# Triangle attention stage rebuilt: two score passes on 32-row tiles, maximum read from PSUM, exponential at the copy, tiles turned by head half

## The diff under test

The change rewrites the triangle stage up to the output projection.

- Transposes, keys and queries are issued interleaved by chunk, and queries are no longer masked. VectorE copies the turned tokens to the upper 64 partitions; keys are made from the lower copy, queries from the upper.
- The score of one j is two matmuls with 32 rows (four pairs' channels of one head half) and 64 columns, instead of one with 128 rows and 128 columns. Two values of j and two head halves take the four row groups; the two head halves of one j write one PSUM bank, the two values of j write different banks.
- All scores are computed twice. In the first pass VectorE keeps a running maximum of each 128 x 448 block straight from PSUM. The negative maximum is split into two bfloat16 pieces. In the second pass TensorE first adds these pieces to each bank by two bfloat16 matmuls with the identity and then accumulates the scores; ScalarE takes the exponential as it copies the bank to SBUF. VectorE adds up the exponentials beside it.
- One reciprocal of a 128 x 224 tile replaces the four of 128 x 784; 14 matmuls a pair with a picking matrix spread it, and ScalarE copies the result.
- Turning is done by 64 x 64 tiles, 16 matmuls for 8 values of l, and copied out 448 elements a partition at a time; for the first pair VectorE takes every second copy. Units of the loop are now ordered by the half of the head's 8 channels, not by head; each is still 1,792 elements a partition and 32 matmuls, now all of 16 columns.

The diff, cut to its core (of the lines taken away none is shown; they are in the listing above):

```diff
+        PREP = [("T", 0), ("T", 1)]
+        for c in range(NC):
+            PREP += [("K", c), ("Q", c)] + [("T", c + 2)] * (c + 2 < NC)
+        FIRST_V = len(PREP)
+        PREP += [("V", c) for c in range(NC)]
+        PREP_BY = {"T": lambda c: "act", "K": lambda c: K_BY[c], "Q": lambda c: "act" if K_BY[c] == "dve" else "dve", "V": lambda c: "act"}
...
+        def s_bank(t, b):
+            return S_BANKS[2 * (t % 2) + b]
+        def keys_of(t, b):
+            return slice(4 * t + b, 4 * t + b + 3, 2)
...
+                    w, r = (wk, 0) if what == "K" else (wq, C)
+                    mm = pe.matmul(pt[:, 0:CH], w[r:r + C, :], xT[r:r + C, c * CH:(c + 1) * CH], start=True, stop=True)
+                if what == "V":
...
+                        for v in range(2):
+                            x_j = shifted(xT[C * v:C * v + C, :], n_ * W, [[1, JP]]) if v == 0 else shifted(xT[C * v:C * v + C, :], n_, [[W, JP]])
+                            mm = pe.matmul(pt[64 * v:64 * v + JP, m * C:(m + 1) * C], x_j, wv[C * v:C * v + C, 0:C], start=True, stop=True)
                 mm.then_inc(prep_mm, 1)
...
+            def score_tiles(t, alone):
+                for step in range(2):
+                    for b in range(2):
+                        for s in range(2):
+                            j, r = 4 * t + 2 * step + b, 32 * (2 * b + s)
+                            mm = pe.matmul(ps[64 * s:64 * s + JP, s_bank(t, b), step * HW:(step + 1) * HW].rearrange("p (h l) -> p h l", l=W),
+                                           shifted(qT[r:r + 32, :], j, [[W, JP]]), km[r:r + 32, :, j * W:(j + 1) * W], start=alone, stop=alone or step == 1)
+                return mm
...
+            for t in range(GROUPS):
+                if t >= 2:
+                    pe.wait_ge(max_out, 2 * (t - 1))
+                score_tiles(t, True).then_inc(max_mm, 1)
+                if t % 2:
+                    prepare(FIRST_V + t // 2)
+            pe.wait_ge(less_ready, 1)
+            for t in range(GROUPS):
+                if t >= 2:
+                    pe.wait_ge(exp_done, 2 * (t - 1))
+                for b in range(2):
+                    for n in range(PIECES):
+                        pe.matmul(ps[:, s_bank(t, b), 0:2 * HW].rearrange("p (j x) -> p j x", j=2), ident_b[:, :],
+                                  less[:, n, :].unsqueeze(1).broadcast_to([P, 2, HW]), start=(n == 0), stop=False)
+                score_tiles(t, False).then_inc(s_mm, 1)
...
+            def transposes(p, tls):
+                if p == 0:
+                    pe.wait_ge(exp_done, 2 * GROUPS)
+                ring = len(FIRST_T_BANKS) if p == 0 else 2
+                for tl in tls:
+                    if tl >= ring:
+                        e = turned_by(p, tl - ring)
+                        pe.wait_ge(t_by[e], taken_turns(p, tl - ring, e))
+                    for m in range(TL):
+                        for r in (0, 64):
+                            mm = pe.matmul(ps[r:r + JP, t_bank(p, tl), m * H:(m + 1) * H], shifted(S[r:r + JP, slot(p), 0, :], TL * tl + m, [[W, JP]]), ident[r:r + JP, r:r + H], start=True, stop=True)
                     mm.then_inc(t_mm, 1)
...
             emptied(len(PREP) - 1)
             for p in range(HH):
                 if p == 0:
...
+                all_turned(p)
                 if p >= 2:
                     pe.wait_ge(pair_done, p - 1)
                 for u in range(UNITS):
...
+                    dh, ub = u // NU, u % NU
                     if ub == 0:
...
+                        pe.wait_ge(v1s_done, 2 * p + dh + 1)
+                    if u == NU:
+                        pe.wait_ge(rec_ready, 1)
+                        if p:
+                            pe.wait_ge(rsum_done, p)
+                        for ii in range(IIS):
+                            mm = pe.matmul(ps[:, 6 + ii // 7, (ii % 7) * W:(ii % 7 + 1) * W], pick[:, GR * ii:GR * ii + GR, :, :, :].rearrange("p g x s d -> p (g x s d)"),
+                                           rec[:, slot(p) * W:(slot(p) + 1) * W], start=True, stop=True)
+                        mm.then_inc(pick_mm, 1)
                     if u >= NU and p + 1 < HH:
...
+                        transposes(p + 1, [ub])
                     buf = (p * UNITS + u) % WB
                     pe.wait_ge(dve_unit, p * UNITS + u + 1)
                     for r in range(2):
                         ii = 2 * ub + r
...
+                        for d in range(DH):
                             for g in range(GR):
...
+                                at = DK + dh * V1S + ((GR * ii + g) * DH + d) * PITCH - (DH * dh + d)
+                                mm = pe.matmul(ps[32 * g:32 * g + 2 * DK, 2 + 2 * (p % 2) + ii // 7, (ii % 7) * W:(ii % 7 + 1) * W],
+                                               v1s_[:, at:at + 2 * DK], wv_[:, buf, GR * r + g, d, :], start=(dh == 0 and ii % 7 == 0 and d == 0), stop=(dh == 1 and ii % 7 == 6 and d == DH - 1))
...
+                    engine.activation(xT[0:C, cols].rearrange("p (r w) -> p r w", w=W), pt[0:C, :].rearrange("p (r w) -> p r w", w=ROW)[:, :, 0:W], ACT.Copy).then_inc(prep_act, 1)
+                if what == "T" and e == "dve":
+                    engine.wait_ge(prep_act, prepared(n)[1])
+                    engine.tensor_copy(xT[C:2 * C, cols], xT[0:C, cols]).then_inc(x_twice, 1)
                 if what in "KQ" and PREP_BY[what](c) == e:
...
+                    if what == "K":
...
+        def turns_out(engine, e, p, tl):
+            engine.wait_ge(t_mm, p * NTL + tl + 1)
+            plain_copy(engine, e, E[:, p % 2, :, TL * tl:TL * tl + TL], ps[:, t_bank(p, tl), 0:TL * H].rearrange("p (l i) -> p i l", l=TL)).then_inc(t_by[e], 1)
...
+            def values_out(c):
+                n = PREP_AT["V", c]
                 act.wait_ge(prep_mm, n + 1)
...
+                pt = ps[:, PREP_BANKS[n % len(PREP_BANKS)], :]
+                for s in range(2):
+                    rows, cs = slice(64 * s, 64 * s + 64), slice(HH * DK * s, HH * DK * (s + 1))
+                    act.activation(v1p[rows, 8 * c:8 * c + 8, :], pt[0:64, :].rearrange("p (i c) -> p i c", c=C)[:, :, cs], ACT.Copy)
+                    ins = act.activation(v2s[rows, :, :, 8 * c:8 * c + 8].rearrange("p h d l -> p (h d) l"), pt[64:128, :].rearrange("p (l c) -> p c l", c=C)[:, cs, :], ACT.Copy)
+                ins.then_inc(prep_act, 1)
             for c in range(NC):
...
+                                   ps[:, s_bank(t, b), 0:2 * HW].rearrange("p (j h l) -> p j h l", j=2, h=HH), ACT.Exp).then_inc(exp_done, 1)
             act.wait_ge(v1s_cleared, 1)
             for p in range(HH):
...
+                for tl in range(NTL):
+                    if turned_by(p, tl) == "act":
+                        turns_out(act, "act", p, tl)
+                for dh in range(2):
+                    if p:
+                        act.wait_ge(dve_used, (p - 1) * UNITS + (dh + 1) * NU)
+                    for s in range(2):
+                        rows = slice(64 * s, 64 * s + 64)
+                        ins = act.activation(shifted(v1s[dh][rows, :], s * DK, [[DH * PITCH, H], [PITCH, DH]]), v1p[rows, :, p * DK + DH * dh:p * DK + DH * dh + DH], ACT.Copy)
                     ins.then_inc(v1s_done, 1)
...
+                act.wait_ge(pick_mm, p + 1)
+                act.activation(rsum[p].rearrange("p (f n) -> p f n", f=2), ps[:, 6:8, 0:HC], ACT.Copy).then_inc(rsum_done, 1)
             for n in range(4):
                 hf, gp = n // 2, n % 2
...
         def weighted(engine, p, u, buf):
...
+            dh, ub = u // NU, u % NU
+            e = E[:, p % 2, UI * ub:UI * ub + UI, :].unsqueeze(2).broadcast_to([P, UI, DH, W])
+            v = v2s[:, p, DH * dh:DH * dh + DH, :].unsqueeze(1).broadcast_to([P, UI, DH, W])
             return engine.tensor_tensor(wv_[:, buf, :, :, :], e, v, ALU.mult)
...
+            def maxima():
+                for t in range(GROUPS):
+                    dve.wait_ge(max_mm, t + 1)
+                    for b in range(2):
+                        n, src = 2 * t + b, ps[:, s_bank(t, b), 0:2 * HW].rearrange("p (j x) -> p j x", j=2)
+                        if n == 0:
+                            dve.tensor_copy(mx[:, :, :], src).then_inc(max_out, 1)
+                            continue
+                        dve.wait_ge(max_out, n)
+                        dve.tensor_tensor(mx[:, :, :], src, mx[:, :, :], ALU.max).then_inc(max_out, 1)
+                dve.wait_ge(max_out, 2 * GROUPS)
+                dve.tensor_tensor(mx[:, 0, :], mx[:, 0, :], mx[:, 1, :], ALU.max).then_inc(max_step, 1)
+                dve.wait_ge(max_step, 1)
+                dve.tensor_scalar(less[:, 0, :], mx[:, 0, :], -1.0, None, ALU.mult).then_inc(max_step, 1)
+                dve.wait_ge(max_step, 2)
+                dve.scalar_tensor_tensor(less[:, 1, :], mx[:, 0, :], -1.0, less[:, 0, :], ALU.mult, ALU.subtract).then_inc(less_ready, 1)
+            def add_up():
+                for n in range(2 * GROUPS):
```

(158 more changed lines are left out.)

98 lines of the change are left out of this document (21 added, 77 removed).

## The program it belongs to

```python
q = (x @ Wq).reshape(B, N, N, H, dk)      # k, v1, v2 likewise; N = 56, H = dk = 8
scores = jnp.einsum('bijhd,bjlhd->bijlh', q, k) / jnp.sqrt(jnp.float32(dk))
att = jax.nn.softmax(scores, axis=2)
out = jnp.einsum('bijlh,bijhd,bjlhd->bilhd', att, v1, v2)
attn_out = out.reshape(B, N, N, D) @ Wo
h = layer_norm(x + attn_out, g_agg, be_agg)
h = layer_norm(jax.nn.relu(h @ W1 + b1) @ W2 + b2 + h, g_out, be_out)
```

## Baseline

| | before |
|---|---|
| time, median of 3 runs | 939.37 us (938.84 to 941.86) |
| the profiled execution: time | 940.0 us |
| the profiled execution: span of the slowest core | 938.1 us |
| TensorE matmul busy | 722.4 us (77%) |
| VectorE busy | 618.9 us (66%) |
| ScalarE busy | 346.9 us (37%) |
| GpSimd busy | 87.7 us (9%) |
| mean granted clock of TensorE on this core | 0.884 |

### One profiled run, no edit

How to read it: one execution, slowest core, us unless ns; L and a number is a source line. 1 busy time by engine, 2 the same in 40 slices (tenths; PEclk the granted TensorE clock), 3 DMA queues, 4 the chain that set the end, 5 groups by cost and what they waited for, 6 DMA issues and landing times. The chain is left out here.

```text
span 938.1 us, 18260 instructions; the slowest of 8 cores (933.3 to 938.1 us)
## 1 busy us (share of the span) xinstructions
PE 722.4 (77%) x7906; PEld 398.3 (42%) x7906; DVE 618.9 (66%) x893; ACT 346.9 (37%) x648; POOL 87.7 (9%) x67
## 2 busy tenths in 40 slices
PE   4899999999988987756685573787885777885277
PEld 2443333333335975545564242433333423333256
DVE  4946666666436466999989457487567387567624
ACT  2233333343436366434230353515622315621112
POOL 5200000000010100000010000004004014002200
PEclk9769999999989999878787776999999799997559
DMA  2200000000000000000000000000000000000001
GB/s 62 67 0 1 1 1 1 1 1 1 1 0 1 1 2 3 3 4 2 4 4 3 1 0 1 1 0 1 1 1 0 1 1 0 1 1 0 1 2 37
DMA packets 14690, 4.99 MB, mean 5 GB/s; under 512 B 13011, under 2 KB 14611, under 8 KB 14611
## 3 DMA queue, kind: packets, MB, share of 16 engines
q1 hardware_dynamic: 13869, 3.73, 1.7%
q10 hardware_dynamic: 742, 0.09, 0.1%
HBM read 3.02 MB, written 0.80 MB: 4 GB/s over the span
## 5 line engine op out<-in xcount | busy, mean ns | idle before, releaser
L339 DVE TENSOR_REDUCE nl_part<-nl_banks 112x1 f32<-112x448 f32 x196 | 116.4, 620 | 57.6 <-PE nl_banks L185 56.1
L294 ACT ACTIVATE nl_probs<-nl_banks 128x896 f32<-128x896 f32 (+1 forms) x91 | 80.8, 888 | 131.8 <-PE nl_banks L212 131.8
L606 PE MATMUL tri_banks<-tri_area,tri_values 128*16 128x56 f32 (+1 forms) x3584 | 67.1, 239 | 52.4 <-DVE tri_area L780 51.8
L780 DVE TENSOR_TENSOR tri_area<-tri_area,tri_v2s 128x1792 f32<-128x1792 f32 x42 | 82.2, 2020 | 17.9 <-ACT tri_area L721 17.9
L225 PE MATMUL nl_banks<-nl_probs,nl_g 128*33 128x448 f32 (+1 forms) x350 | 87.6, 561 | 0.0
L606 PEld LDWEIGHTS tri_banks<-tri_area,tri_values 128*16 128x16 f32 (+1 forms) x3584 | 56.9, 107 | 63.9 <-DVE tri_area L780 46.3
L185 PE MATMUL nl_banks<-nl_phi_high,nl_theta_high 128*112 128x448 bf16 x196 | 72.9, 398 | 12.4 <-DVE nl_part L339 10.2
L1110 PE MATMUL gat_banks<-gat_gather,nodes 128*64 128x98 f32 (+1 forms) x448 | 46.2, 358 | 29.6 <-PEq L440 15.4
L211 PE MATMUL nl_banks<-nl_theta_high,nl_phi_high 128*128 128x448 bf16 (+1 forms) x175 | 63.1, 361 | 1.0 <-ACT nl_theta_low L277 0.9
L185 PEld LDWEIGHTS nl_banks<-nl_phi_high,nl_theta_high 128*112 128x112 bf16 x196 | 24.6, 134 | 91.2 <-DVE nl_part L339 65.0
L212 PE MATMUL nl_banks<-nl_theta_low,nl_phi_low 67*128 67x448 bf16 (+1 forms) x175 | 63.0, 360 | 0.0
(11 more groups left out here) (233 smaller groups left out, 1230.8 us busy)
## 6 DMA issues: line engine op xcount, KB each, us to landing
out_dram<-fft_Y SPq DMA_DIRECT2D x8, 98.0 KB
nl_x_in<-in_x_dram SPq DMA_DIRECT2D x1, 448.0 KB
nl_x_in<-in_x_dram SPq DMA_DIRECT2D x1, 432.0 KB
gat_wvp<-in_graph_wvp_dram SPq DMA_DIRECT2D x2, 192.0 KB
gat_wqk<-in_graph_wqk_dram SPq DMA_DIRECT2D x1, 256.0 KB
fft_tab<-in_dft_dram SPq DMA_DIRECT2D x1, 146.0 KB, 3.5
tri_wo<-in_L_conv_Wo_dram SPq DMA_DIRECT2D x8, 8.0 KB
gat_rows<-in_L_conv_g_dram SPq DMA_DIRECT2D x4, 32.0 KB
```

Of the source, the lines that this page charges most:

```text
L294: act.activation(probs[0:rows, n % 2, 0:m, :], ps[0:rows, at_:at_ + m, 0:NQ], ACT.Exp).then_inc(probs_ready, 1)
L339: dve.tensor_reduce(part[:, t, kc:kc + 1], bank[0:TT, 0:NQ], AX.X, ALU.max).then_inc(dve_out, 1)
L606: mm = pe.matmul(ps[32 * g:32 * g + m, 2 + 2 * (p % 2) + ii // 7, (ii % 7) * W:(ii % 7 + 1) * W], v1s[s][:, GR * ii + g, q, :], wv_[:, buf ...
L780: return engine.tensor_tensor(wv_[:, buf, :, :, :], e, v, ALU.mult)
```

## On the chip

| | before | after |
|---|---|---|
| time, median of 6 runs each | 939.11 us (935.98 to 941.86) | 947.34 us (942.86 to 948.25) |
| the profiled execution: time | 940.0 us | 948.13 us |
| the profiled execution: span of the slowest core | 938.1 us | 946.1 us |
| TensorE matmul busy | 722.4 us | 755.5 us |
| VectorE busy | 618.9 us | 595.3 us |

What follows compares the result with a forecast made beforehand. VectorE was taken to set the loop's pace: about 124 us, 32 us less, with the loop starting about 8 us earlier. That is 40 us off 939.4, so 899 us, range 882 to 920, with 0.90 for faster.

Steps and rivals of the forecast that it cites:

- the loop over head pairs: Loop over head pairs: VectorE sets the pace; about 124 us instead of 155.8 us, 32 us less.
- 117 us of products and outputs: Loop over head pairs, VectorE: 56 products at 2.02 us each and four outputs of 0.97 us.
- 2 us of small steps: Loop, VectorE: what stays once maxima, subtractions and large reciprocals are taken out, about 2 us.
- 5 us for waits: Loop: allowance because TensorE also turns the next pair's tiles in a pair's second half and spreads the reciprocals.
- 1.2 + 1 us a unit, and the spreading: Second half of a pair, TensorE: 1.2 us for a unit's 32 matmuls, about 1 us turning, plus spreading reciprocals.
- turning 8 values: Second half of a pair, TensorE: turning the next pair's tiles adds about another 1 us a unit.
- the start: Ahead of the loop: both score passes, first pair's turning, v1 buffer clearing and preparation; loop starts about 8 us earlier.
- The first score pass: Ahead of the loop: goes at VectorE's pace, 28 maxima of about 0.65 us each, some 19 us.
- Preparation: Ahead of the loop: preparation some 4 us shorter.
- The second pass: Second score pass, ahead of the loop: bfloat16 matmuls added to each group, about 25 us on TensorE.
- the 32-row score tiles run one after another: Strongest way to a slower end: 224 score matmuls at about 0.4 us, 90 us; about 955 us; slower had 0.08.
- the 35 us counted for them: Score matmuls, TensorE: 224 counted at 35 us, resting on the four row groups working side by side.

## Review

### Why the prediction was wrong

The forecast was 899 us, 40 us less than before; 947 us was measured, 8 us more. Its sum was missed by 25 us in the loop over head pairs and by 22 us ahead of it.

**The main cause: in the second half of each pair TensorE, not VectorE, sets the pace.** The forecast took VectorE as the pace of the whole loop: 117 us of products and outputs, 2 us of small steps, 5 us for waits, 124 us. The part on VectorE was right: maxima, subtractions and large reciprocals left the loop, and the products kept their 2.02 us. But the change turns the next pair's seven tiles behind the middle of a pair, after 14 matmuls that spread the reciprocals. There TensorE was busy for 20.00 of 20 us and VectorE for 9.7 us; products started 2.94 us apart, and VectorE then stood 6.4 us at the pair's end. The waits ahead of products came to 33.9 us, nearly all of them inside the loop. With the same turning spread over units 1 to 12 of the pair, no matmul shorter, the kernel took 929.9 us instead of 947.3 us, which is faster than before: with this work in another place alone, the change is a gain. The mistake was to compare the two engines by their sums over a pair and to cover the rest by 5 us. In the half that holds all the turning, even the forecast's own numbers (1.2 + 1 us a unit, and the spreading) were above VectorE's 2 us.

**The term that was mis-sized: turning 8 values was taken as about 1 us and took 2.09 us.** That 1 us is what the old form takes (1.14 us for eight 128 x 128 transposes). The new form does 16 float32 matmuls, recorded as 32 with as many weight loads, each of 64 columns that lie 56 elements apart. In the trace the old form starts a record about every 110 ns, eight for 8 values; the new one starts two records together about every 118 ns, sixteen times. With the columns stored next to each other and nothing else altered in the turning, the same 32 records took 1.14 us, and the kernel 934.4 us, which is faster than before too. Neither the tile's height (128 rows instead of 64: 57.6 us of turning against 57.5 us, 946.9 us in all) nor the shared bank (two banks: 57.5 us, 950.9 us in all) had anything to do with it. The trace of before could have told: value matmuls of one shape ran at 31 ns a record with adjacent weights and at 60 ns with strided ones, but one group held both.

**Ahead of the loop** the start was forecast 8 us earlier and came 14 us later.
- The first score pass, forecast at VectorE's pace (19 us), took 27.0 us with its closing steps. VectorE's 27 maxima after the first block were 16.9 us, but TensorE was busy for 27.6 of 28 us, because the value matmuls run between the score groups: 14.7 us of them. The forecast does not name them. Contracting them over 128 rows changed nothing (14.9 us). Half of them take strided weights: these loads took 211 ns, the adjacent ones 133 ns, close to the turning's 210 ns with strided and 141 ns with adjacent columns. That the stride sets their time too is likely, but no run changed their layout.
- Preparation was forecast 4 us shorter and got 3.6 us longer. From 280 to 292 us TensorE worked at a granted clock of 0.54, near its lower level of 1.2 GHz; before, 279 to 288 us had 0.77. In the stretch ahead of it TensorE was busy for 4.1 of 7 us in both. That the interleaved order of transposes, keys and queries brought this about was not tried.
- The second pass took 28.6 us (25 forecast). Turning the first pair took 14.1 us; 9.0 us with adjacent weights.

**What was feared and did not happen:** that the 32-row score tiles run one after another, for 955 us. (The row it was priced from gives 0.47 us a matmul, 26.4 us for 56, and not 0.4 us.) The 224 score matmuls, recorded as 448, kept TensorE busy for 29.3 us, 0.13 us each, less than the 35 us counted for them. The Trainium skill, "TensorEngine Tiling (Array Packing)", section Key Properties, says that different tiles load weights and multiply in parallel; for 32-row tiles with 224 moving columns the trace agrees: records start in fours 6 to 7 ns apart, the next four about 190 ns later, where before one record of 224 columns started every 233 ns. The turning's records start in twos on 64-row and on 128-row tiles alike, so their equal time (57.5 and 57.6 us) says nothing against it.

**A limit that the forecast did not have:** with adjacent weights and the turning spread, the loop still took 133.0 us, 9 us above the forecast of 124 us, and the time was 928.2 us, no better than with the turning spread alone. TensorE then stood still for 23 us in a stretch of 108 us, in gaps that lie 128 matmul records with their 128 weight loads, or a multiple of that, apart. Each gap ended 1.2 to 1.6 us after a packet of about 16 KB had landed on the queue that the profile calls instruction, and these packets came 3.86 us apart. The loop takes 34 of them, about 131 us at that distance, which is an estimate from these two numbers and lies above the 124 us forecast. So TensorE seems to wait for its instructions there. It was not tried with fewer of them, and in the change as it was these gaps are missing, so they are not what made it slower.

### What to carry to other kernels

Compare two engines stretch by stretch, not over a loop's whole body: work added to the engine that is idle on average is free only where that engine is idle, and here moving it by half a pair was worth 17 us. Cost a rewritten step by what it makes the engine load and issue, and split a group that holds two access patterns before its mean is used. For short matmuls, the stride of the stationary operand is part of their price, and so is their number: where nothing else is waited for, look whether the gaps recur after a fixed count of instructions.

### What was not expected of the hardware

- Loading 64 float32 weight columns 56 elements apart makes a short matmul take nearly twice as long as adjacent ones: 60 against 31 ns a record in the trace of before, 2.09 against 1.14 us for 16 turning matmuls by experiment.
- The other side of adjacent columns is a strided write: with j innermost ScalarE's exponential copy of 128 x 448 went from 0.54 to 0.97 us and VectorE's sum from 0.63 to 0.94 us. The second pass kept its length (28.5 against 28.6 us).
- With the turning spread and its weights adjacent, TensorE showed gaps of up to 1.9 us that lie a multiple of 128 matmul records apart, 23 us from 372 to 480 us, each ending 1.2 to 1.6 us after an instruction packet of about 16 KB. With the spread alone they were 6.2 us, with adjacent weights alone 8.9 us, in the change as it was none.
